# Graph attention kernel: leaky relu of the scores as one parametric-relu pass, and all loops written out

**Trace summary.** One profiled execution on the slowest core, in us unless ns is written; L12 is line 12 of the kernel. 1 busy time (PEld: TensorE's weight loads), 2 busy tenths in 40 slices (PEclk: granted clock), 3 DMA queues, 4 the chain that ended last, 5 costly groups with the idle time before them and its releaser, 6 DMA issues.

```text
span 574.3 us, 8931 instructions
## 1 busy us (share of the span) xinstructions
PE 516.8 (90%) x3008; PEld 306.6 (53%) x3008; DVE 427.4 (74%) x571; ACT 455.0 (79%) x380; POOL 31.5 (5%) x65
## 2 busy tenths in 40 slices
PE   7997889998989979798989998898989897988896
PEld 6743335544545545454545555454645554666785
DVE  6577868898979797888889898998989896221111
ACT  3476977999879797989998988999999985445570
POOL 3100000000000000000000000000000000002121
PEclk8899999999989999999999999999999999989999
DMA  8026437999999999999999999999999999958511
GB/s 311 11 94 275 88 60 136 232 201 228 210 195 235 179 233 187 216 205 229 201 229 214 222 223 203 234 212 226 205 232 218 212 217 206 195 163 220 128 57 37
DMA packets 300281, 108.78 MB, mean 189 GB/s; under 512 B 284736, under 2 KB 295376, under 8 KB 297696
## 3 DMA queue, kind: packets, MB, share of 16 engines
q1 hardware_dynamic: 300224, 108.45, 88.4%
q10 hardware_dynamic: 32, 0.01, 0.0%
HBM read 30.81 MB, written 6.32 MB: 65 GB/s over the span
## 4 chain that ended last, share of the span: by engine, by line
SPq 25%; ACT 18%; issue 15%; PE 15%; DMA 13%; DVE 13%; DVEq 0%; ACTq 0%; POOLq 0%
SPq L332 13%; SPq L340 7%; ACT logits L590 6%; PE ps_relu L911 6%; ACT probs_hi L598 5%; DMA probs_hi_t<-probs_hi 5%; DVE probs_lo L1096 5%; DMA x<-in_x 3%; PE ps_q L845 3%; ACT ps_relu L582 3%; SPq L349 2%; PE ps_q L821 2%; DVE logits L1087 1%; DMA mask_t<-mask_t 1%; PE ps_relu L744 1%
## 5 line engine op out<-in xcount | busy, mean ns | idle before, releaser
L845 PE MATMUL ps_q<-h_w_split,probs_hi_t 128*128 128x512 f16 x1024 | 244.9, 383 | 31.0 <-DMA probs_hi_t<-probs_hi 29.5
L845 PEld LDWEIGHTS ps_q<-h_w_split,probs_hi_t 128*128 128x128 f16 x1024 | 94.5, 98 | 143.4 <-issue 27.6
L582 ACT ACTIVATE ps_relu<-dst_rows,src_bias 128x2048 f32<-128x2048 f32 x63 | 123.9, 1967 | 42.5 <-DVE small L1087 42.3
L1087 DVE CUSTOM_DVE_ANT_0 logits<-ps_relu,adj_rows 128x2048 f32<-128x2048 f32 x48 | 109.9, 2289 | 21.4 <-PE ps_relu L831 19.9
L854 PE MATMUL ps_q<-h_w_split,probs_lo_t 128*128 128x256 f16 x1024 | 122.2, 273 | 0.6 <-DMA probs_lo_t<-probs_lo 0.6
L1096 DVE SCALAR_TENSOR_TENSOR probs_lo<-logits,small,probs_hi 128x2048 f16<-128x2048 f32 x48 | 112.7, 2348 | 8.7 <-ACT probs_hi L598 8.7
L854 PEld LDWEIGHTS ps_q<-h_w_split,probs_lo_t 128*128 128x128 f16 x1024 | 100.1, 98 | 24.6 <-DMA probs_lo_t<-probs_lo 1.1
L590 ACT ACTIVATE logits<-logits,small 128x2048 f32<-128x2048 f32 x48 | 95.4, 1989 | 0.0
L598 ACT ACTIVATE probs_hi<-logits,small 128x2048 f16<-128x2048 f32 x48 | 95.4, 1988 | 0.0
L911 PE MATMUL ps_relu<-hidden_split,mask_columns 128*128 128x512 f32 x240 | 58.1, 400 | 5.8 <-ACT mask_columns L644 4.3
L911 PEld LDWEIGHTS ps_relu<-hidden_split,mask_columns 128*128 128x128 f32 x240 | 45.6, 192 | 16.3 <-ACT mask_columns L644 3.0
(11 more groups left out here) (106 smaller groups left out, 334.6 us busy)
## 6 DMA issues: line engine op xcount, KB each, us to landing
adj_rows<-in_adj SPq DMA_DIRECT2D x16, 1024.0 KB, 6.4
dst_rows<-dst_scratch SPq DMA_DIRECT2D x4, 1024.0 KB, 5.9
x_all<-in_x SPq DMA_DIRECT2D x4, 512.0 KB, 6.9
x<-in_x SPq DMA_DIRECT2D x16, 128.0 KB, 2.6
x_scratch<-x SPq DMA_DIRECT2D x16, 128.0 KB, 1.8
out<-out_rows SPq DMA_DIRECT2D x16, 128.0 KB, 1.7
hidden_scratch<-hidden SPq DMA_DIRECT2D x15, 128.0 KB, 2.2
hidden_in<-hidden_scratch SPq DMA_DIRECT2D x2, 768.0 KB, 5.4
```

The lines of the kernel that those rows point to most:

```text
L582: nc.scalar.activation(R[:, :], rows, ACT.Relu, scale=(1.0 - SLOPE) / SLOPE, bias=src[:, bass.ds(u, 1)]).then_inc(relu_ready, 1)
L845: last = nc.tensor.matmul(ACC[parity][:, :], TA[:, e, b, :], H[:, h, b, :], start=(h == 0 and b == 0), stop=False)
L1087: nc.vector.tensor_tensor_reduce(out=logits_of(h, parity), in0=R[:, :], in1=ADJ[:, parity, :], scale=-1.0, scalar=3.0e38, op0=ALU.add, op1 ...
```

**Old kernel.**

| | before |
|---|---|
| three timed runs, us | 573.85, 575.63, 581.57 |
| median, us | 575.63 |
| profiled execution: span, us (its own time is not listed apart from the three) | 574.3 |
| instructions | 8931 |
| TensorE (PE) busy, us and share | 516.8, 90% |
| ScalarE (ACT) busy | 455.0, 79% |
| VectorE (DVE) busy | 427.4, 74% |
| GpSimd (POOL) busy | 31.5, 5% |
| packets of the main DMA queue, share of 16 engines' span | 88.4% |
| mean granted TensorE clock (share of full) | 0.984 |

**Task.**

```python
h  = maximum(layernorm(x), 0)
ht = (h @ W).reshape(N, 4, 256).transpose(1, 0, 2)
src = einsum('hnd,hd->hn', ht, a[:, :256, 0])
dst = einsum('hnd,hd->hn', ht, a[:, 256:, 0])
e   = leaky_relu(src[:, :, None] + dst[:, None, :], 0.01) + adj[None]
att = softmax(e, axis=-1)                       # 4 heads x 2048 x 2048
x   = x + einsum('hij,hjd->hid', att, ht).mean(axis=0)
h   = maximum(layernorm(x), 0)
A   = (adj != 0)
x   = x + A @ (h @ W1 + b1) / A.sum(axis=0)[:, None]
```

**Patch.** The weights that give `src` and `dst` are no longer scaled by the slope, and `src` no longer by (1 - slope)/slope; ScalarE makes the whole leaky relu in one activation (`Prelu`, with the row `dst`, the bias `src` and `alpha` 0.01), and VectorE waits for that. The `seed` products leave TensorE (4 for each of 64 units; one spread of the row for unit 0 stays). All hardware loops become Python loops, on every engine, so that indices are constants; the increments of the `passed_...` semaphores, which stood after waits in the loops, go.

```diff
-            nc.scalar.activation(src..., SRT..., ACT.Copy, scale=(1.0 - SLOPE) / SLOPE).then_inc(src_ready, 1)
+            nc.scalar.activation(src..., SRT..., ACT.Copy).then_inc(src_ready, 1)
...
-            def relu_term(u, h):
+            def leaky_term(u, h):
...
-                if not isinstance(u, int):
-                    act.sem_inc(passed_act, 1)
-                nc.scalar.activation(R[:, :], rows, ACT.Relu, scale=(1.0 - SLOPE) / SLOPE,
-                                     bias=src[:, bass.ds(u, 1)]).then_inc(relu_ready, 1)
+                nc.scalar.activation(R[:, :], rows, ACT.Prelu, bias=src[:, u:u + 1],
+                                     alpha=SLOPE).then_inc(leaky_ready, 1)
...
-            def seed(u, h):
-
-                pe.wait_ge(relu_ready, u + 1)
-                for c in range(4):
-                    rows = slice(32 * c, 32 * c + 3 * HEADS)
-                    last = nc.tensor.matmul(R[:, BANK * c:BANK * (c + 1)],
-                                            SEL[rows, h:h + 1].to_broadcast([3 * HEADS, P]), DP[rows, :],
-                                            start=False, stop=True, skip_group_check=True)
-                last.then_inc(seeded, 1)
...
                 for b in range(NB):
-                    if b == NB // 2 and has(u + 4):
-                        seed(u + 4, h)
                     last = nc.tensor.matmul(ACC[parity][:, :], TA[:, e, b, :], H[:, h, b, :], ...)
...
-                if g % 5 == 0 and 1 <= g // 5 <= 4:
-                    seed(g // 5 - 1, g // 5 - 1)
...
-                last = nc.vector.tensor_scalar(WAX..., WAP..., SLOPE, None, ALU.mult)
+                last = nc.vector.tensor_copy(WAX..., WAP...)
...
-                vec.wait_ge(seeded, u + 1)
-                if not isinstance(u, int):
-                    vec.sem_inc(passed_vec, 1)
+                vec.wait_ge(leaky_ready, u + 1)
                 nc.vector.tensor_tensor_reduce(out=logits_of(h, parity), in0=R[:, :], in1=ADJ[:, parity, :], ...)
...
-            block_loop(pe, body)
+            for ib in range(NB):
+                body(ib, ib % 2)
```

More of the change, by code:

```diff
@@ L108, in mask_slot @@
         def mask_slot(b):
-            return AT[:, bass.ds(b, 1), :, :, :].rearrange("p b c i t -> p (b c i t)")
+            return AT[:, b:b + 1, :, :, :].rearrange("p b c i t -> p (b c i t)")
         HT1 = alias("h1_t", [P, FK, P], fp32, "x1_norm")
@@ L149, in mask_rows_of @@
         def mask_rows_of(b):
-            if isinstance(b, int) and b >= NB - 2:
+            if b >= NB - 2:
                 return mask_slot(0) if b == NB - 2 else MRL[:, :]
@@ L155, in mask_t @@
         def mask_t(c, half):
-            return MTF[:, half:half + 1, :, :, :] if isinstance(c, int) and c == 0 else AT[:, bass.ds(2 * c + half, 1), :, :, :]
+            return MTF[:, half:half + 1, :, :, :] if c == 0 else AT[:, 2 * c + half:2 * c + half + 1, :, :, :]
         def row_buffers(b):
-            return (HN1L, HT1L, HIDL) if isinstance(b, int) and b == NB - 1 else (HN1, HT1, HID)
+            return (HN1L, HT1L, HIDL) if b == NB - 1 else (HN1, HT1, HID)
         def mask_of(q, j):
-            return MCX[:, q - BUFS, :, :] if isinstance(q, int) and q == BUFS else MC[:, j, :, :]
+            return MCX[:, q - BUFS, :, :] if q == BUFS else MC[:, j, :, :]
         HIN = alias("hidden_in", [P, CH, 2, F], fp32, "adj_rows")
@@ L178, in psum @@
             return ctx.enter_context(nc.psum_tensor(name, [P, cols], fp32))
-        R = psum("ps_relu", N)
+        R = psum("ps_leaky", N)
         Q = psum("ps_q", N)
@@ L221, in gnn_kernel @@
         hw_summed, hw_hi_ready, hw_lo_ready = sem("hw_summed"), sem("hw_hi_ready"), sem("hw_lo_ready")
-        relu_ready, seeded = sem("relu_ready"), sem("seeded")
+        leaky_ready = sem("leaky_ready")
         logits_ready = sem("logits_ready")
@@ L244, in gnn_kernel @@
         deg_summed, rdeg_ready, out_ready = sem("deg_summed"), sem("rdeg_ready"), sem("out_ready")
-        passed_vec, passed_act, passed_pool, passed_sp = (
-            sem("passed_vec"), sem("passed_act"), sem("passed_pool"), sem("passed_sp"))
         PARTS = [(0, 3), (3, 6), (6, 7), (7, 8)]
@@ L253, in has @@
         def has(u):
-            return not isinstance(u, int) or 0 <= u < UNITS
+            return 0 <= u < UNITS
         def past(u, least):
[L259 to L269, removed]
+            return u >= least
         def final(ib):
-            return isinstance(ib, int) and ib == NB - 1
+            return ib == NB - 1
         def logits_of(h, parity):
@@ L293, in _ @@
             sp.dma_start(B1[:, :], b1.partition_broadcast(P)).then_inc(b1_in, 16)
-            def passed(b):
-                if not isinstance(b, int):
-                    sp.sem_inc(passed_sp, 1)
             def store_hidden(b):
                 sp.wait_ge(hid_ready, b + 1)
-                passed(b)
-                sp.dma_start(hid_dram[bass.ds(b * P, P), :], row_buffers(b)[2][:, :]).then_inc(hid_stored, 16)
+                sp.dma_start(hid_dram[b * P:(b + 1) * P, :], row_buffers(b)[2][:, :]).then_inc(hid_stored, 16)
             def store_x1(b):
                 sp.wait_ge(x1_ready, b + 1)
-                passed(b)
-                sp.dma_start(x1_dram[bass.ds(b * P, P), :], X1[:, :]).then_inc(x1_stored, 16)
+                sp.dma_start(x1_dram[b * P:(b + 1) * P, :], X1[:, :]).then_inc(x1_stored, 16)
             def load_residual(b):
@@ L311, in load_residual @@
                     sp.wait_ge(norm1_ready, b)
-                    passed(b)
                     sp.wait_ge(x1_stored, 16 * b)
-                    passed(b)
-                sp.dma_start(X1[:, :], x[bass.ds(b * P, P), :]).then_inc(xres_in, 16)
+                sp.dma_start(X1[:, :], x[b * P:(b + 1) * P, :]).then_inc(xres_in, 16)
             def load_adj(ib, parity):
-                if isinstance(ib, int) and ib == 1:
+                if ib == 1:
                     sp.wait_ge(pieces_ready, 1)
@@ L322, in load_adj @@
                     sp.wait_ge(probs_lo_ready, 4 * ib - 4)
-                    passed(ib)
-                sp.dma_start(ADJ[:, parity, :], adj[bass.ds(ib * P, P), :]).then_inc(adj_in[parity], 16)
+                sp.dma_start(ADJ[:, parity, :], adj[ib * P:(ib + 1) * P, :]).then_inc(adj_in[parity], 16)
             def transpose_hi(u, e):
                 sp.wait_ge(probs_hi_ready, u + 1)
-                passed(u)
                 if past(u, 2):
                     sp.wait_ge(hi_multiplied, u - 1)
-                    passed(u)
                 sp.dma_start_transpose(TA[:, e, :, :], PA[:, e, :]).then_inc(hi_in[e], 16)
@@ L368, in slot @@
                     transpose_lo(u + 2, h % 2)
-                if h == 1 and not (isinstance(ib, int) and ib + 2 >= NB):
+                if h == 1 and ib + 2 < NB:
                     load_adj(ib + 2, parity)
-                if isinstance(ib, int) and ib == NB - 2 and h == 3:
+                if ib == NB - 2 and h == 3:
                     transpose_mask(0)
                     transpose_mask(1)
-                if isinstance(ib, int) and ib == NB - 2 and h == 1:
+                if ib == NB - 2 and h == 1:
                     sp.wait_ge(probs_lo_ready, UNITS - 4)
@@ L406, in body @@
                     slot(ib, h, parity)
-            block_loop(sp, body)
+            for ib in range(NB):
+                body(ib, ib % 2)
             load_hidden(2)
@@ L425, in store @@
                 sp.wait_ge(out_ready, 2 * c + t + 1)
-                if not isinstance(c, int):
-                    passed(c)
-                rows = paired(out)[:, bass.ds(c, 1), t, :].rearrange("p b f -> p (b f)")
+                rows = paired(out)[:, c:c + 1, t, :].rearrange("p b f -> p (b f)")
                 sp.dma_start(rows, OUT[:, t, :]).then_inc(out_stored[t], 16)
@@ L436, in _ @@
                     transpose_mask(11 + 2 * q)
-            with sp.Fori(2, CH) as c:
+            for c in range(2, CH):
                 for t in range(2):
@@ L463, in rstd_of @@
                 pool.wait_ge(mv_ready, b + 1)
-                pool.sem_inc(passed_pool, 1)
                 nc.gpsimd.tensor_scalar(veps[:, :], mv[:, 1:2], EPS, None, ALU.add).then_inc(veps_ready, 1)
                 pool.wait_ge(veps_ready, b + 1)
-                pool.sem_inc(passed_pool, 1)
                 nc.gpsimd.tensor_tensor(rstd[:, :], veps[:, :], power[:, 0:1], ALU.pow).then_inc(rstd_ready, 1)
-            rstd_of(0)
-            with pool.Fori(1, NB) as b:
+            for b in range(NB):
                 rstd_of(b)
@@ L477, in half_x1 @@
                 pool.wait_ge(out_half_ready, q + 1)
-                pool.sem_inc(passed_pool, 1)
                 if past(q, BUFS):
                     pool.wait_ge(out_ready, q - BUFS + 1)
-                    pool.sem_inc(passed_pool, 1)
-                res = X1R[:, bass.ds(c, 1), t, :].rearrange("p b f -> p (b f)")
+                res = X1R[:, c:c + 1, t, :].rearrange("p b f -> p (b f)")
```

(60 more changed lines are left out.)

**Outcome.** Faster: a run takes 0.8% less time than it did.

| | before | after |
|---|---|---|
| median of 19 runs, us | 576.92 (573.85 to 581.57) | 572.17 (568.44 to 576.79) |
| ratio after / before, 95% interval | | 0.992 (0.990 to 0.9941) |
| span of the profiled execution, us | 574.3 | 566.6 (its own time 568.44, the lowest of the 19) |
| instructions | 8931 | 7453 |
| mean granted TensorE clock | 0.984 | 0.964 |

The kernel became 0.8% faster, 4.8 us by the medians.

What follows compares the result with a forecast made beforehand. The prediction took the DMA transposes, with the adjacency loads between them, to bound the stage of the 64 units. Some 6 us of slack there, perhaps 1 us in the head and nothing in the second layer led to 568 us, between 553 and 581.

Steps and rivals of the forecast that it cites:

- 1 us in the head: Stretch ahead of the 64 units: the four seeds taken out there add perhaps 1 us of gain.
- the transfers bind the stage of the 64 units: Stage of the 64 units: DMA transposes, with adjacency loads between them, end last; DMA share 1.05, rate 218 GB/s.
- the seeds and the shorter chain to the logits would hardly show: First layer: 3.5 us less TensorE time and 2.4 us less ScalarE idling per 26.1 us block, mostly hidden by DMA.
- nothing else bound: Stage of the 64 units: a block could fall to ScalarE's 23.8 us, and 16 blocks would save 37 us.
- 22.9 us of TensorE idle time ahead of the seeds: First layer: idle time in 300 us that the change takes from TensorE, beside 17.0 us of seed products.
- the DMA would give back some 6 us of unevenness in the first layer: First layer: DMA gives back only slack lost to uneven arrivals, some 0.4 us of a block, 6 us in all.
- The second layer stays: Second layer: its time does not change, so no gain was counted there.
- written-out loops change no transfer: All loops: every transposed or loaded byte stays, so writing the loops out leaves the transfers as they were.
- The rival, a dearer pass: ScalarE's parametric relu takes a second 1.97 us stretch, 5.6 us more per block, about 665 us; slower by over 2%: 0.10.

**Why the prediction was right in its range, and where its terms were off.**

The measured change is 4.8 us (576.92 to 572.17 us, 0.8%). The forecast added 6 us in the first layer and 1 us in the head, the stretch ahead of the 64 units, and named 568 us, within 553 to 581 us. The total lies in the range in part by luck: most of the gain came from the second layer, where the forecast had nothing, and the first layer gave less than forecast.

**Main cause.** Most of the gain, some 2 to 3.5 of the 4.8 us, comes from the second layer, where written-out loops made one wait exact. In the loop, ScalarE's cast of a chunk's mask columns waited for all mask transposes; written out, it waits for its own chunk's. With only the second layer's five loops written out in the kernel before, 3.3 us were gained (ratio 0.9943, 0.9916 to 0.997); the last three quarters of the second layer took 48.2 us in its profile, 50.3 before and 48.1 after. With that coarse wait alone put back into the kernel after, it lost 0.6% (3.5 us). TensorE's stall behind the late cast was 1.6 us before, none after, and 3.1 us with the wait put back, so this last kernel shows the wait dearer than it had been. The rest, 1.3 to 2.7 us, is not shown to come from any one step: the kernel before gained 1.3 us when it lost only the seed products (ratio 0.9977, 0.994 to 1.0015), and that interval includes no gain at all.

**That the transfers bind the stage of the 64 units: right, and shown.** The prediction read it from the rate: an isolated transpose moved 210 to 218 GB/s, and the whole stage ran at 218. Leaving out half of the low part's transposes, with all products kept, took the kernel before from 576.94 to 553.13 us. That it is the rate which binds, and not the order in the one queue, is not shown, since fewer bytes also shorten the queue. The Trainium skill ("DMA: Bandwidth & Descriptors", section "Latency and other measured facts") gives 261 GB/s as the effective rate of a DMA transpose whose middle dimension isn't contiguous, and some 350 to 400 for a contiguous one; by either figure, as an estimate, a stage at 218 GB/s would have had slack. The rows here show 210 to 218 for a transpose by itself, and the measurement decides.

**That the seeds and the shorter chain to the logits would hardly show: right for the kernel with hardware loops only.** There, taking out the seeds gave 1.3 us. In the kernel with all loops written out, which took 580.87 us (ratio 1.0035) with the seeds, taking them out is worth some 6.6 us, so how the gain is shared out depends on the order of the two edits. From before to after, a block stayed at 26.1 us though 16 us of TensorE work went. Freed time turned into a wait: TensorE stood 32.0 us for high-part transposes from 190 to 490 us, against 22.3 us before. With the transfers relieved the whole change gave 17.1 us (553.13 to 536.06 us), about 14 of them in the first layer. A block then took 24.3 us with ScalarE busy 97.7 of 100 us; the prediction had 23.8 us, ScalarE's work, for the case that "nothing else bound".

The prediction also counted 22.9 us of TensorE idle time ahead of the seeds. That row is the weight loads' own, which wait while products run: TensorE's products idled 3.2 us ahead of the seeds, and 25.5 of the 300 us in all. What the seeds held was at most 17.0 + 3.2 us, 1.8 us of a block and not 3.5. The forecast sum doesn't use this term.

**That the DMA would give back some 6 us of unevenness in the first layer: mis-sized.** Its 0.4 us of a block were worked out from no row. With the seeds alone taken out the gain was 1.3 us, not clear of zero, and the 1 us forecast for the head did not show: the products of the 64 units start at 84.4 us in both profiles. The wait comes about once per block (12 times in the ten blocks from 200 to 460 us), mostly at one place, behind the adjacency load of 1 MB in the same queue. The queue engine's timeline of after, one block:

```profile
333.35 1.14 SPq L303 DMA_DIRECT2D adj_rows<-in_adj  x1
334.60 5.38 SPq L309 DMA_TRANSPOSE probs_hi_t<-probs_hi  x1
340.07 1.94 SPq L315 DMA_TRANSPOSE probs_lo_t<-probs_lo  x1
342.10 2.65 SPq L309 DMA_TRANSPOSE probs_hi_t<-probs_hi  x1
```

The high-part transpose behind the load takes 5.38 us to issue, where the next one takes 2.65. Nothing in the change moves that load.

**"The second layer stays": wrong, the step that failed.** It gave some 2 to 3.5 us. The prediction took the loops as a matter of transfers and instructions and didn't read what the waits inside them became as numbers. The row was on the page of before: 8.2 us of ScalarE idle time ahead of `mask_columns`, ended by the last mask transposes.

**That written-out loops change no transfer, and so nothing in the first layer: not so by themselves.** With all loops written out and the seeds kept, the kernel was 0.35% slower than before (1.0004 to 1.0066), although its second layer was as short as after's. VectorE then waited 33.1 us for seeds from 200 to 460 us, 8.6 us before. The data that the kernel moves did stay the same, but from 190 to 470 us 19 packets of instructions were loaded where there were 8 before. Whether these loads are the reason is not shown; the cause stays open. Only together with the missing seeds did the written-out loops cost the first layer nothing that shows.

**The rival, a dearer pass: did not come.** The parametric relu took 1962 ns, the relu 1965. The Trainium skill ("ScalarE activation tables: per-element evaluation and per-set limits", section "What a function is on this engine") says that with the same operands an instruction costs the same whichever table it reads, and puts one table load between functions of different sets; the trace agrees with the first, and shows one table load of 1283 ns in the whole kernel, before and after alike.

**What to carry to other kernels.**

Read the waits inside a hardware loop: one that can't name its own index and waits for the whole set hides time that writing the loop out gives back, here some 2 to 3.5 us. When an engine loses work in a stage that transfers bind, look for the same time as a wait on the transfer; the whole change was worth 17.1 us here, in place of 4.8, once the queue had room. A product that sits in the middle of another stream on an engine hands that stream's delays to everyone who waits for the product. When a change has two parts, measure each from both ends: the seeds were worth 1.3 us with the one kind of loop and 6.6 us with the other.

**What the runs showed of the hardware that was not expected.**

TensorE's granted clock fell when it lost work: from 0.984 to 0.964 over the span, and to 0.953 in the kernel before with the seeds alone taken out. In the trace of after the fall follows a long wait for transposes, here in one block (start us, us, what, idle before it; then two windows, the clock is the third figure from the end):

```profile
289.70 5.31 PE L798 MATMUL ps_q<-h_w_split,probs_hi_t 128*128 128x512 f16 x16 [4.15 <-DMA probs_hi_t<-probs_hi]
...
302.66 3.62 PE L798 MATMUL ps_q<-h_w_split,probs_hi_t 128*128 128x512 f16 x16
```

```profile
289.70:294.90 5.20, 5.20 (x17) 2.06 (x18) 3.00 (x5) 5.20 (x5) 0.00 (x0) 0.67 1.08 208
302.60:306.10 3.50, 3.50 (x19) 1.62 (x17) 3.50 (x2) 3.50 (x4) 0.00 (x0) 1.00 1.05 225
```

After 4.15 us of idling the sixteen products take 5.31 us at a mean granted clock of 0.67, between the levels of 1.2 and 2.4 GHz; at full clock they take 3.62 us. Before, in the same block, TensorE idled 1.71 us, and the products after it ran at their usual pace (1.90 us for eight). So this longer wait cost TensorE another 1.7 us of its own time. Not every wait does: of the twelve waits for high-part transposes from 200 to 460 us, six (2.42 to 4.15 us long) were followed by products at a mean clock of 0.67 or 0.68, and six (0.22 to 2.48 us long) by products at full pace, so the length of the wait alone doesn't decide it.
